# Constant matmuls in TensorE's gaps, merged placement instructions, a router padded to 128 rows and two best experts by row maxima

## The diff under test

`keep_warm(n)` issues n matmuls of the constant `ones` with 512 columns of constants into a part of PSUM that nothing reads. It is called in the attention's last two steps and behind them, at the start of the routing, in each router step ahead of the logits, ahead of the first placement matmuls (seven), and five times at the start of the experts. `take_logits` now only copies the logits; `choose` finds the two best experts by row maxima, for the first 18 tiles in step 6 and for the last six behind the loop. The router's low part is padded with zeros to 128 rows. The placement's one-hot instructions handle both choices at once, GpSimd has two multiplications per pair in place of three, and it and ScalarE start when the slot matrix is there, not both matrices.

```diff
+                def keep_warm(n):
+
+                    for _ in range(n):
+                        nc.tensor.matmul(psb[:, 256 * KI:256 * KI + 512], ones[:], con[:, 0:512], start=True, stop=True)
+
                 def before():
                     transposes(0, 0)
                     queries(0, 0, x_after=False)
 
                     if more(t, 1):
                         queries(t + 1, 1 - u, x_after=more(t, 2))
+                    else:
+                        keep_warm(2)
                     outer(t, u)
                     if more(t, 2):
                         inner(t + 2, u)
+                    else:
+                        keep_warm(3)
                     back(t, u)
                     if more(t, 2):
                         inner_rest(t + 2, u)
+                    else:
+                        keep_warm(1)
                     project(t, u)
                 schedule(pe, before, step)
+                keep_warm(2)
...
-            rt_hi, rt_lo = sb("rt_hi", [P, EXP]), sb("rt_lo", [LO, EXP])
+            rt_hi, rt_lo = sb("rt_hi", [P, EXP]), sb("rt_lo", [P, EXP])
-            ft_hi, ft_lo = sb("ft_hi", [P, 2, N3]), sb("ft_lo", [LO, 2, N3])
+            ft_hi, ft_lo = sb("ft_hi", [P, 2, N3]), sb("ft_lo", [P, 2, N3])
...
+                nc.gpsimd.memset(rt_lo[LO:P], 0.0).then_inc(padded, 1)
+                pool.wait_ge(padded, 1)
+                nc.gpsimd.memset(ft_lo[LO:P], 0.0).then_inc(padded, 1)
+                pool.wait_ge(padded, 2)
...
-                    for n, (k, m, factor) in enumerate(((0, 1, gate), (1, 0, taken), (1, 1, gate))):
-                        nc.gpsimd.tensor_tensor(of_slot[:, u, k, :, m], in_slot[:, u, k],
-                                                factor[:, k, ds(t * 3, 3)].unsqueeze(2).to_broadcast([P, 3, SLOTS]), MUL).then_inc(pool_step, 1)
-
-                        pool.wait_ge(pool_step, t * 3 + n + 1)
-                        pool.sem_inc(turn, 1)
+                    nc.gpsimd.tensor_tensor(of_slot[:, u, :, :, 0], in_slot[:, u],
+                                            taken[:, :, ds(t * 3, 3)].unsqueeze(3).to_broadcast([P, 2, 3, SLOTS]), MUL).then_inc(pool_step, 1)
+
+                    pool.wait_ge(pool_step, t * 2 + 1)
+                    pool.sem_inc(turn, 1)
+                    nc.gpsimd.tensor_tensor(of_slot[:, u, 1, :, 1], in_slot[:, u, 1],
+                                            gate[:, 1, ds(t * 3, 3)].unsqueeze(2).to_broadcast([P, 3, SLOTS]), MUL).then_inc(pool_step, 1)
+                    pool.wait_ge(pool_step, t * 2 + 2)
                     pool.sem_inc(slot_ready, 1)
...
-                def numbers_of(t, u):
+                def gates_of(t, u):
 
                     act.wait_ge(one_hot, t + 1)
 
                     if late(t, BUF):
                         act.wait_ge(placed, t + 1 - BUF)
                     for n in range(3):
-                        last = nc.scalar.activation(of_slot[:, u, 0, n, 0], in_slot[:, u, 0, n], ACT.Identity, bias=zeros[:, 0:1],
-                                                    scale=taken[:, 0, ds(t * 3 + n, 1)])
-                    last.then_inc(number_ready, 1)
+                        last = nc.scalar.activation(of_slot[:, u, 0, n, 1], in_slot[:, u, 0, n], ACT.Identity, bias=zeros[:, 0:1],
+                                                    scale=gate[:, 0, ds(t * 3 + n, 1)])
+                    last.then_inc(gate_ready, 1)
                 for t in range(PAIRS):
-                    numbers_of(t, t % BUF)
+                    gates_of(t, t % BUF)
...
                 def take_logits(t, u):
                     dve.wait_ge(logit_ps, t + 1)
-                    nc.vector.tensor_copy(logit[:], psb[:, LG + 512 * u:LG + 512 * u + 24].rearrange("p (k e) -> p k e", k=3)).then_inc(logits_out, 1)
-                    dve.drain()
-                    for k in range(3):
-                        nc.vector.max(best[:, k], logit[:, k])
-                    dve.drain()
-                    for k in range(3):
-                        nc.vector.max_index(besti[:, k], best[:, k], logit[:, k])
-                    nc.vector.tensor_copy(top[:, ds(t * 3, 3)], best[:])
-                    dve.drain()
-                    nc.vector.tensor_copy(topf[:, ds(t * 3, 3)], besti[:])
+                    nc.vector.tensor_copy(logit[:, ds(t * 3, 3)], psb[:, LG + 512 * u:LG + 512 * u + 24].rearrange("p (k e) -> p k e", k=3)).then_inc(logits_out, 1)
+
+                def choose(c):
+
+                    n = c.stop - c.start
+
+                    def of_tiles(ap):
+                        return ap.unsqueeze(2).to_broadcast([P, n, EXP])
+                    valid = con[:, C_TOKV + c.start:C_TOKV + c.stop]
+                    back = back_e[:].unsqueeze(1).to_broadcast([P, n, EXP])
+                    for k, (x, oh) in enumerate(((logit, oh1), (rest, oh2))):
+                        nc.vector.reduce_max(best[:, k, c], x[:, c], axis=AX)
+                        dve.drain()
+                        nc.vector.tensor_tensor(equal[:, c], x[:, c], of_tiles(best[:, k, c]), ALU.is_equal)
+                        dve.drain()
+                        nc.vector.tensor_tensor(equal[:, c], equal[:, c], back, MUL)
+                        dve.drain()
+                        nc.vector.reduce_max(chosen_e[:, k, c], equal[:, c], axis=AX)
+                        dve.drain()
+                        nc.vector.tensor_tensor(oh[:, c], back, of_tiles(chosen_e[:, k, c]), ALU.is_equal)
+                        dve.drain()
+                        if k == 0:
+                            nc.vector.scalar_tensor_tensor(rest[:, c], oh1[:, c], -3e38, logit[:, c], MUL, ADD)
+                            dve.drain()
+                        nc.vector.tensor_tensor(oh[:, c], oh[:, c], of_tiles(valid), MUL)
+                    nc.vector.tensor_tensor(gap[:, c], best[:, 1, c], best[:, 0, c], SUB)
+                    dve.drain()
+                    nc.vector.tensor_tensor(sel[:, c], oh1[:, c], oh2[:, c], ADD)
 
                 def before():
                     second_norm(0, 0)
                 def step(t, u):
                     if more(t, 2):
                         second_norm(t + 2, u)
+                    elif t == PAIRS - 2:
+                        dve.wait_ge(iotas, 4)
+                        dve.drain()
+                        choose(slice(0, 3 * t))
                     take_logits(t, u)
                 schedule(dve, before, step)
                 dve.drain()
-                nc.vector.tensor_tensor(gap[:], top[:, :, 1], top[:, :, 0], SUB).then_inc(gap_ready, 1)
-                dve.drain()
-                dve.wait_ge(iotas, 3)
-                dve.drain()
-
-                def tiles_bc(ap):
-                    return ap.unsqueeze(2).to_broadcast([P, TILES, EXP])
-                experts_bc = iota_e[:].unsqueeze(1).to_broadcast([P, TILES, EXP])
+                choose(slice(TILES - 6, TILES))
+                dve.drain()
+                nc.vector.memset(keep[:, :, 0:1], 0.0).then_inc(gap_ready, 1)
...
-                for k, oh in enumerate((oh1, oh2)):
-                    nc.vector.tensor_tensor(prod[:], oh[:], pos[:], MUL)
-                    dve.drain()
-                    nc.vector.reduce_sum(posf[:, k], prod[:], axis=AX)
-                    dve.drain()
+                nc.vector.tensor_tensor(prod[:], oh[:], pos[:].unsqueeze(1).to_broadcast([P, 2, TILES, EXP]), MUL)
+                dve.drain()
+                nc.vector.reduce_sum(posf[:], prod[:], axis=AX)
+                dve.drain()
...
-                    for k in range(2):
-                        nc.vector.tensor_tensor(in_slot[:, u, k], iota_s[:].unsqueeze(1).to_broadcast([P, 3, SLOTS]),
-                                                place[:, 1, k, ds(t * 3, 3)].unsqueeze(2).to_broadcast([P, 3, SLOTS]), ALU.is_equal)
-                        last = nc.vector.tensor_tensor(of_row[:, u, k], iota_r[:].unsqueeze(1).to_broadcast([P, 3, P]),
-                                                       place[:, 0, k, ds(t * 3, 3)].unsqueeze(2).to_broadcast([P, 3, P]), ALU.is_equal)
-                    last.then_inc(one_hot, 1)
+                    nc.vector.tensor_tensor(in_slot[:, u], iota_s[:].unsqueeze(1).unsqueeze(1).to_broadcast([P, 2, 3, SLOTS]),
+                                            place[:, 1, :, ds(t * 3, 3)].unsqueeze(3).to_broadcast([P, 2, 3, SLOTS]), ALU.is_equal).then_inc(one_hot, 1)
+                    nc.vector.tensor_tensor(of_row[:, u], iota_r[:].unsqueeze(1).unsqueeze(1).to_broadcast([P, 2, 3, P]),
+                                            place[:, 0, :, ds(t * 3, 3)].unsqueeze(3).to_broadcast([P, 2, 3, P]), ALU.is_equal).then_inc(row_hot, 1)
...
+                def keep_warm(n):
+
+                    for _ in range(n):
+                        nc.tensor.matmul(psb[:, WARM:WARM + 512], ones[:], con[:, 0:512], start=True, stop=True)
+                keep_warm(3)
                 pe.wait_ge(w_in, 48)
+                pe.wait_ge(padded, 2)
 
...
```

(92 more changed lines are left out.)

## The program it belongs to

```python
h = h + attn(_layernorm(h))                  # 12 heads, one inner gradient step
residual = _layernorm(h)                     # h = h + ffn(residual)
tokens = _layernorm(residual) * g + b
logits = tokens @ router_w                   # 192 x 8
topw, topi = jax.lax.top_k(softmax(logits), 2)
topw = topw / jnp.sum(topw, axis=-1, keepdims=True)
gates = zeros((T, 8)).at[arange(T)[:, None], topi].set(topw)
y = einsum('etf,efd->etd', silu(einsum('td,edf->etf', tokens, w1)), w2)
out = residual + einsum('te,etd->td', gates, y)
```

## The kernel as it stood

| what | value |
| --- | --- |
| runs | 743.54, 746.4, 749.49 us; median 746.4 us |
| profiled execution | 744.8 us, span 742.7 us, mean granted clock 0.887 |
| TensorE busy | 616.8 us, 83% |
| VectorE busy | 432.3 us, 58% |
| ScalarE, GpSimd busy | 226.4 us, 224.3 us |
| routing stage, from its first instruction to the last slot copy | 382.7 to 457.7 us |
| expert stage | from there to the end |

### One profiled run, no edit

One profiled execution on the slowest core, in us unless ns is written; L12 is line 12 of the kernel. 1 busy time (PEld: TensorE's weight loads), 2 busy tenths in 40 slices (PEclk: granted clock), 3 DMA queues, 4 the chain that ended last, 5 costly groups with the idle time before them and its releaser, 6 DMA issues. The chain is left out here.

```text
span 742.7 us, 12686 instructions
## 1 busy us (share of the span) xinstructions
PE 616.8 (83%) x3284; PEld 519.0 (70%) x3285; DVE 432.3 (58%) x1258; ACT 226.4 (30%) x518; POOL 224.3 (30%) x238
## 2 busy tenths in 40 slices
PE   5487799887868999997649735999999999999993
PEld 2376356555567777775539734889898898898893
DVE  3698466646156888788356584344545545545542
ACT  0112233305234444443027222332232232232230
POOL 7200000000677700000000034255455454454452
PEclk9799999979579999999555557799999999999998
DMA  8633500000322200000005800122222222222210
GB/s 196 165 98 83 176 11 0 0 1 3 109 86 85 64 2 1 0 0 0 1 18 167 316 0 11 23 34 36 42 37 37 42 32 35 42 37 37 41 26 0
DMA packets 28368, 38.95 MB, mean 52 GB/s; under 512 B 6416, under 2 KB 24802, under 8 KB 28090
## 3 DMA queue, kind: packets, MB, share of 16 engines
q1 hardware_dynamic: 17592, 27.59, 12.6%
q0 software_dynamic: 10752, 11.08, 9.2%
HBM read 28.07 MB, written 9.76 MB: 51 GB/s over the span
## 5 line engine op out<-in xcount | busy, mean ns | idle before, releaser
L1557 POOL DMA_INDIRECT out_h<-exp_ys,exp_into x52 | 82.6, 1588 | 123.0 <-DVE exp_ys L1638 118.6
L1700 PE MATMUL ps<-down_w,exp_hT 128*128 x624 | 112.0, 329 | 1.5 <-DVE exp_hT L1627 1.1
L1700 PEld LDWEIGHTS ps<-down_w,exp_hT 128*128 128x128 f32 x624 | 100.1, 190 | 4.1 <-issue 2.0
L1591 ACT ACTIVATE exp_hs<-ps 128x768 f32<-128x768 f32 x52 | 42.1, 810 | 185.1 <-PE ps L1681 185.1
L1614 DVE COPY exp_meta<-exp_xs 128x1 f32<-128x1 f32 x52 | 8.0, 154 | 123.7 <-ACT exp_xg L1584 123.7
L1548 POOL DMA_INDIRECT exp_xs<-table,exp_row x52 | 51.5, 991 | 23.1 <-issue 15.6
L1627 DVE COPY exp_hT<-ps 128x768 f32<-128x768 f32 x52 | 49.3, 949 | 4.8 <-PE ps L1691 4.8
L1681 PE MATMUL ps<-all_upA_hi,exp_xA_hi 128*128 x104 | 41.1, 396 | 9.6 <-DVE exp_xB L1621 8.0
L1052 PE MATMUL ps<-att_wall_hi,ttt_xt_hi 128*128 128x192 f32 (+1 forms) x144 | 40.0, 362 | 6.4 <-issue 6.4
L1691 PE MATMUL ps<-all_ident,exp_hs 128*128 128x128 f32 x312 | 43.3, 276 | 0.9 <-ACT exp_hs L1591 0.9
L1691 PEld LDWEIGHTS ps<-all_ident,exp_hs 128*128 128x128 f32 x312 | 37.8, 143 | 2.5 <-ACT exp_hs L1591 1.4
(11 more groups left out here) (362 smaller groups left out, 1437.1 us busy)
## 6 DMA issues: line engine op xcount, KB each, us to landing
down_w<-in_fw SPq DMA_DIRECT2D x1, 4608.0 KB, 14.5
image_winb<-in_win SPq DMA_DIRECT2D x8, 480.0 KB, 4.2
image_w5s<-in_w SPq DMA_DIRECT2D x5, 720.0 KB, 13.1
ttt_up<-in_fw SPq DMA_DIRECT2D x16, 192.0 KB, 2.3
ttt_up<-in_fw SPq DMA_DIRECT2D x32, 96.0 KB, 2.5
table<-route_xs SPq DMA_DIRECT2D x8, 289.5 KB, 2.8
out_h<-all_h SPq DMA_DIRECT2D x16, 96.0 KB
text_later<-early_tok SPq DMA_DIRECT2D x1, 1323.0 KB
```

The lines of the kernel that those rows point to most:

```text
L1557: pool.indirect_dma_start(out=acc, out_offset=bass.IndirectOffsetOnAxis(ap=into[:, u:u + 1], axis=0), in_=ys[:, u], in_offset=None, comput ...
L1591: nc.scalar.activation(hs[:, u].rearrange("p (b f) -> p b f", b=2), psb[:, 1024 * u:1024 * u + 1024].rearrange("p (b f) -> p b f", b=2)[:, ...
L1700: last = nc.tensor.matmul(psb[:, YC:YC + DM], hT[:, u, c], down_w[:, ds(e, 1), c].rearrange("p a d -> p (a d)"), start=(c == 0), stop=(c = ...
```

## A guess before measuring

The prediction took TensorE, mostly at the lower clock from 350 us until the first expert tiles, to set the router loop's pace. Its terms summed to about -19 us; less a fifth, that gave 731 us, range 720 to 745 us.

## Timing with the edit

Run time went down by 2.9%.

The changed kernel takes 723.86 us (median; runs 721.44 to 729.74) against 746.49 us before on the same chip: ratio 0.971, 95% interval 0.964 to 0.978, or 22.6 us less. The profiled execution has a span of 719.6 us against 742.7 us and a mean granted clock of 0.947 against 0.887.

What follows compares the result with a forecast made beforehand.

Steps and rivals of the forecast that it cites:

- Attention tail: TensorE's work in 350 to 380 us, some 14 us busy, halves at the higher clock, less what fillers delay: -6 us.
- Router loop: Eight router steps fall from 4.31 us to about 3.4 us each, filler included, at the full clock: -7 us.
- The slower outcome that the prediction named: Fillers fail to hold the clock in the router loop and lengthen TensorE's path: 763 us; slower by over 1% 0.09.
- Padding the router's low part to 128 rows: In the router's logit matmuls, zero rows added to the low part cost no columns: 0 us.
- Placement: Seven fillers fit TensorE's wait, 18 matmuls shrink from 6.03 us, earlier slots and merged instructions add: -4 us.
- First expert tiles: At the start of the experts, the higher clock gives -3 us; a filler ending after the first gather costs +0.5 us.
- Row maxima: Replacing the top eight moves VectorE's work out of the router loop but puts about 4 us behind it: 0 us.
- The fifth taken off for a lagging clock: Across the whole forecast, the summed gain of about 19 us is cut by a fifth because the clock may lag.

## Looking back

### Why the prediction was right, and where its terms were off

The prediction was 731 us, range 720 to 745, faster with a chance of 0.77; 723.86 us was measured, 22.6 us less than before where some 15 us less were forecast. The mechanism was right in the main; one term put at zero was not, and the one for the router loop came close to the measured value by luck.

The main cause is the one it named: constant matmuls in TensorE's gaps hold its clock at the upper level. Added alone to the kernel before they brought it from 748.3 to 731.7 us, 17 us of the 22.6 (interval 12 to 22 us); taken out of the changed kernel, they left 740.0 us, with a granted clock of 0.50 in the router loop. The other 6 to 8 us come from the merged placement and the padding.

- Attention tail, predicted at -6 us from some 14 us of TensorE work in 350 to 380 us that halve: -8.0 us. The work was misread: TensorE is busy 6.24, 8.06 and 5.64 us there, 19.9 us in all, so the term was too small from the start. And the fillers end before their successors' data are there (0.56 us earlier in one gap, 0.22 us in the shortest), so there was nothing to subtract. How sure the gain is varies: in two of six executions that have these fillers the clock fell once in the tail, which then gained 5.4 us only. The kernel before, behind the stretch from 350 to 360 us:

```profile
360.00:370.00 10.00, 8.06 (x32) 6.20 (x30) 2.57 (x7) 0.00 (x0) 0.00 (x0) 0.67 0.01 2
370.00:380.00 10.00, 5.64 (x19) 4.72 (x18) 4.42 (x26) 0.97 (x2) 0.00 (x0) 0.50 0.00 0
```

- Router loop, predicted at -7 us, eight steps of 3.4 us in place of 4.31: -8.0 us with 2.81 us per step. That the two numbers lie close is luck. The 3.4 us was right for the kernel that it described: fillers and full clock without padding gave 3.37 us (393.25 to 396.62). But the loop as a whole got only 3.4 us shorter with the fillers alone, and 3.5 us with everything but the padding; the other 4.6 us are the padding's. Eight times 0.9 us was too much: of the seven intervals between the eight logit copies of the kernel before, five took about 4.3 us, but the first only 2.92 us (below) and the last 3.14 us. The slower outcome that the prediction named, fillers that do not hold the clock, did not come: the granted clock was 1.00 in 390 to 400 us. Taking the loop's single filler out made it come, 3.74 us per step at 0.50. The first copies of the kernel before:

```profile
393.52 0.17 DVE L1335 COPY route_logit<-ps 128x24 f32<-128x24 f32 x1
...
396.44 0.18 DVE L1335 COPY route_logit<-ps 128x24 f32<-128x24 f32 x1
...
400.76 0.18 DVE L1335 COPY route_logit<-ps 128x24 f32<-128x24 f32 x1 [0.93 <-PE ps L1474]
```

- **The step that failed: "Padding the router's low part to 128 rows costs no columns, 0 us."** It costs none, but it saves 4.6 us of loop, 3.6 us with the choice behind it (0.6 us of that because the clock fell in the last pair without padding). With 64 and 128 rows in turn, logit matmuls start 0.32 us apart at the full clock, with 128 rows throughout 0.22 us. Ordering the unpadded matmuls by row count, two changes per step in place of six, brought a step from 3.37 to 3.00 us. So the change of row count is what costs, not the 64 rows.
- Placement, predicted at -4 us: -5.0 us, but half of the reason was wrong. The prediction had the placement matmuls shrink with the clock. With the merged instructions the stretch takes 18.6 us with fillers and without; with the old instructions and fillers it took 25.5 us, no less than the 23.6 us before (1.8 us of it because the clock fell in the last two pairs). Once the instructions are merged, VectorE and GpSimd pace it, and a faster TensorE gives nothing, since it waits for its operands. In the changed kernel VectorE works without a gap, one pair each 2.03 us:

```profile
424.52 0.98 DVE L1461 TENSOR_TENSOR route_in_slot<-route_iota_s,route_place 128x312 f32<-128x312 f32 x1
425.43 1.20 DVE L1463 TENSOR_TENSOR route_of_row<-route_iota_r,route_place 128x768 f32<-128x768 f32 x1
426.55 0.99 DVE L1461 TENSOR_TENSOR route_in_slot<-route_iota_s,route_place 128x312 f32<-128x312 f32 x1
```

GpSimd beside it has two instructions in the same 2.03 us (the time includes the gaps between them, 0.30 and 0.18 us), where it had three with three gaps before:

```profile
426.11 1.08 POOL L1264 TENSOR_TENSOR route_of_slot<-route_in_slot,route_taken 128x312 f32<-128x312 f32 x1 [0.30 <-POOL route_of_slot L1269]
427.37 0.47 POOL L1269 TENSOR_TENSOR route_of_slot<-route_in_slot,route_gate 128x156 f32<-128x156 f32 x1 [0.18 <-POOL route_of_slot L1264]
428.14 1.09 POOL L1264 TENSOR_TENSOR route_of_slot<-route_in_slot,route_taken 128x312 f32<-128x312 f32 x1 [0.30 <-POOL route_of_slot L1269]
```

- First expert tiles, predicted at -3 us and +0.5 us: -3.4 us and +0.6 us. In three of the six executions with these fillers the clock fell there, and the gain was 0.9 to 2.1 us only.
- Row maxima, predicted at 0 us: with the top-eight instructions in their place the loop took 2.2 us more and the stretch behind it 1.5 us less. The zero held nearly as a sum (0.7 us), not in its parts: the prediction put about 4 us behind the loop, and 1.5 us were found there. In time this kernel could not be told from the changed one.
- The fifth taken off for a lagging clock was not needed in the profiled execution of the changed kernel. In the one with the fillers alone it was: its clock was 0.70 in a part of the tail and 0.64 around the end of the placement, and its five fillers ahead of the experts took 6.46 us in place of 4.53.

The 1.2 us that the remaining expert slots took longer than before stay open. They are there (0.6 to 1.3 us) in all seven executions, without fillers too, against a single profile of the kernel before. Nor was it shown which of VectorE and GpSimd alone paces the placement, nor what each filler outside the router loop is worth by itself.

### What to carry to other kernels

A TensorE that waits, or that is busy with short matmuls, may run at half its clock: look at the granted clock of the stretch before blaming its work. A matmul of constants in a gap that is longer than itself is free. Ahead of it, check what each stretch waits for, since a faster TensorE gives nothing where VectorE or GpSimd set the pace. Then keep the row count of neighbouring small matmuls the same, by padding with zeros. Ordering them by row count brought most of that too, but the order tried here gave a wrong output, and a right one was not run.

### What the hardware showed that was not expected

- Busy is not enough for the upper clock. In the router loop without its filler TensorE was busy 10.00 of 10 us and was granted 0.50; with one matmul of 512 columns per step it was granted 1.00. The Trainium skill, "TensorE: Matmul & The Clock Gate", Part 1, gives 1.2 GHz for idle and 2.4 GHz for busy; the two levels agree with the trace, but by the profile's busy time this stretch was busy and at the lower one, and the measurement decides.
- Neighbouring matmuls of 128 and 64 rows start 0.32 us apart, those with 128 rows throughout 0.22 us, at the full clock; at 0.50 it is 0.52 us against 0.43 us. The weight loads' own records are as long either way, 0.29 and 0.30 us. The Trainium skill, "TensorE: Matmul & The Clock Gate", "LDWEIGHTS (loading the stationary operand)", says that the load's time depends on the columns and not on the rows, and the trace agrees on that. The Trainium skill, same page, Part 2, also says that TensorE pulls loads ahead of running matmuls when their row groups do not conflict or they go to the background buffer. That would fit a load that starts only with its own matmul when the row count changes, which is how it looks without padding (load and matmul both start at 398.50 us). With 128 rows throughout the load's record starts 0.03 us ahead of its matmul's (395.18 against 395.21), which is little beside the 0.10 us between the two spacings. The runs show the cost and not what the engine does inside.
- The same fillers hold the clock in one execution and lose it once in another (attention tail 24.90 or 27.5 us; from the first expert transposes to the second slot's 10.25 to 12.75 us).
